# Mamba output projection: the residual added by TensorE in PSUM, the sum copied back by ScalarE

## The diff under test

TensorE starts each of the two accumulations of the output projection with a product of the residual with an identity. ScalarE copies the sum from PSUM over the residual, between the decays of states 7 and 8. VectorE's addition between scans 6 and 7 is gone. The projection also waits for `added` of an earlier quarter.

```diff
+                    if Q > 3:
+                        pe.wait_ge(added.sem, added.at(Q - 3))
                     for m in range(KC):
+                        pe.matmul(ps[:CP, WB + m, :Q4], ident[:CP, :CP], x[:, m, cols(Q % 4)], start=True, stop=False)
                         for j in range(JC):
                             last = pe.matmul(ps[:CP, WB + m, :Q4], w_now[:, j, m * CP:(m + 1) * CP], yz(Q)[:, j, :],
-                                             start=j == 0, stop=j == JC - 1)
+                                             start=False, stop=j == JC - 1)
                     last.then_inc(out_made.sem, 1)
 
-                def add_out(dve, Q):
+                def take_out(act, Q):
                     if not there(Q):
                         return
-                    dve.wait_ge(out_made.sem, out_made.at(Q + 1))
-                    c = cols(Q % 4)
-                    dve.tensor_tensor(x[:, :, c], x[:, :, c], ps[:CP, WB:WB + 2, :Q4], ALU.add).then_inc(added.sem, 1)
+                    act.wait_ge(out_made.sem, out_made.at(Q + 1))
+                    act.activation(x[:, :, cols(Q % 4)], ps[:CP, WB:WB + 2, :Q4], ACT.Copy).then_inc(added.sem, 1)
...
                     @block.scalar
                     def _(act):
-                        for Q in range(-2, QUARTERS):
+                        for Q in range(-2, QUARTERS + 1):
...
                             Norm.square(act, Q + 2)
                             decays(act, Q, 7)
+                            take_out(act, Q - 1)
                             decays(act, Q, 8)
                             Norm.log(act, Q + 2)
                             Norm.exp(act, Q + 2)
...
                     @block.vector
...
                             scan(dve, Q, 5)
                             scan(dve, Q, 6)
-                            add_out(dve, Q - 1)
                             scan(dve, Q, 7)
                             scan(dve, Q, 8)
```

## What the kernel has to compute

```python
def rmsnorm(x, w):
    return x * lax.rsqrt(jnp.mean(x * x, axis=-1, keepdims=True) + EPS) * w

def mamba_layer(x, p):
    in_w, cw, cb, xp_w, dtw, dtb, a_log, dp, ow, nw = p
    h = rmsnorm(x, nw)
    xz = jnp.einsum('blh,ch->blc', h, in_w)
    u, z = jnp.split(xz, 2, axis=-1)
    u = jax.nn.silu(causal_conv(u, cw, cb))
    proj = jnp.einsum('bli,ci->blc', u, xp_w)
    dt_r, Bm, Cm = (proj[..., :R], proj[..., R:R + N], proj[..., R + N:])
    dt = jax.nn.softplus(jnp.einsum('blr,ir->bli', dt_r, dtw) + dtb)
    A = -jnp.exp(a_log)
    y = selective_scan(u, dt, A, Bm, Cm, dp)   # h = exp(dt*A)*h + dt*u*B ; y = sum over states of h*C
    y = y * jax.nn.silu(z)
    return x + jnp.einsum('bli,hi->blh', y, ow)
```

## Baseline

| | |
|---|---|
| measured time, median of 3 | 4489.63 us (4489.12 to 4490.82) |
| profiled execution: own time, span | 4495.26 us, 4493.5 us |
| busy over the span: PE, DVE, ACT, POOL | 4078.9, 3499.5, 2771.2, 2936.4 us |
| the additions touched (line 1758, 64 of them, 96x576) | 751 ns median each, first at 1378.4, last at 4348.4 us |
| matmuls of the output projection (line 1749) | 199.8 us busy in 768 |

### Profiler output for the unedited kernel

The page is one execution under the profiler, slowest core; times in us unless marked ns, Lnnn a source line. Parts: engine busy times, 40 slices in busy tenths (PEclk is TensorE's granted clock), DMA queues, the critical chain, the costliest instruction groups (busy, mean ns, idle before and its releaser), DMA issues. The chain is left out here.

```text
span 4493.5 us, 46256 instructions
## 1 busy us (share of the span) xinstructions
PE 4078.9 (91%) x15540; PEld 2541.0 (57%) x15540; DVE 3499.5 (78%) x3524; ACT 2771.2 (62%) x5175; POOL 2936.4 (65%) x1494
## 2 busy tenths in 40 slices
PE   6879999989869999999999999999999999999978
PEld 3665485778645555555555555555555555555533
DVE  2563342433159999999999999999999999999971
ACT  1341132123247877878877878878778788787741
POOL 1000000000039999999999999999999999999960
PEclk8878978766869999999999999999999999999996
DMA  2001000000022232322322323223223233232210
GB/s 64 1 1 24 8 1 26 1 19 1 1 98 90 104 121 91 125 100 91 135 91 100 125 91 116 110 90 134 91 93 130 92 109 117 90 128 98 85 50 8
DMA packets 51719, 342.64 MB, mean 76 GB/s; under 512 B 19911, under 2 KB 29808, under 8 KB 34908
## 3 DMA queue, kind: packets, MB, share of 16 engines
q1 hardware_dynamic: 51484, 339.69, 20.6%
HBM read 336.42 MB, written 3.24 MB: 76 GB/s over the span
## 5 line engine op out<-in xcount | busy, mean ns | idle before, releaser
L1701 POOL TENSOR_TENSOR m_hid<-m_hid,m_bcs 128x864 f32<-128x864 f32 x1024 | 2039.2, 2016 | 140.5 <-DVE m_hid L1693 74.0
L1693 DVE TENSOR_TENSOR_SCAN m_hid<-ps,m_hid 128x864 f32<-128x864 f32 x1024 | 1950.2, 1941 | 14.8 <-ACT ps L1612 6.2
L1612 ACT ACTIVATE ps<-m_dt,m_a_neg 128x280 f32<-128x280 f32 x3072 | 1339.9, 484 | 493.6 <-DVE m_hid L1693 490.2
L1723 PE MATMUL ps<-m_hid,ident 128*128 128x512 f32 (+1 forms) x4096 | 1591.0, 528 | 7.7 <-POOL m_hid L1701 7.7
L1723 PEld LDWEIGHTS ps<-m_hid,ident 128*128 128x128 f32 x4096 | 771.3, 190 | 684.3 <-issue 515.6
L1679 POOL TENSOR_TENSOR m_hid<-m_dtu,m_bcs 128x864 f32<-128x864 f32 x448 | 896.0, 2018 | 288.2 <-DVE m_dtu L1544 288.2
L277 POOL MEMSET at_v<- 108x2244 f32 x3 | 5.9, 1967 | 825.9 <-POOLq L121 825.9
L1618 PE MATMUL ps<-m_proj,ident 80*128 80x288 f32 x1152 | 373.9, 424 | 99.1 <-DVE m_hid L1659 34.1
L1670 DVE TENSOR_TENSOR m_hid<-m_dtu,ps 128x864 f32<-128x864 f32 x384 | 386.4, 1034 | 4.9 <-PE ps L1618 4.9
L1618 PEld LDWEIGHTS ps<-m_proj,ident 80*128 80x128 f32 x1152 | 199.4, 190 | 270.7 <-issue 220.9
L1463 DVE SCALAR_TENSOR_TENSOR m_cv<-ps,m_w_conv,m_cv 128x280 f32<-128x280 f32 (+2 forms) x576 | 251.5, 492 | 21.3 <-ACT m_cv L1449 16.7
(11 more groups left out here) (258 smaller groups left out, 4456.7 us busy)
## 6 DMA issues: line engine op xcount, KB each, us to landing
m_bcs<-bc_rows SPq DMA_DIRECT2D x128, 2304.0 KB, 11.9
m_w_next<-in_m_w_scan SPq DMA_DIRECT2D x16, 313.5 KB, 9.1
m_w_in<-in_m_w_in SPq DMA_DIRECT2D x16, 288.0 KB, 3.4
m_w_gate<-in_m_w_in SPq DMA_DIRECT2D x16, 288.0 KB, 14.5
patches<-in_patches SPq DMA_DIRECT2D x6, 576.0 KB, 6.6
moe_w<-in_moe_w SPq DMA_DIRECT2D x2, 1296.0 KB, 11.0
f_w<-in_f_w SPq DMA_DIRECT2D x4, 576.0 KB, 4.8
bc_rows<-m_proj SPq DMA_DIRECT2D x64, 36.0 KB, 1.5
```

What stands on the lines that cost most here:

```text
L1612: last = act.activation(d[:, :, 1:], images(dt[:, Q % 2, j, :])[:, :, 1:], ACT.Exp, scale=a_neg[:, j, n:n + 1])
L1693: dve.tensor_tensor_scan(v, wide(DECAY + 2 * (n % 2)), v, 0.0, ALU.mult, ALU.add).then_inc(scanned.sem, 1)
L1701: pool.tensor_tensor(hid[:, n, :, :], hid[:, n, :, :], bc(bcs[:, Q % 2, ST + n:ST + n + 1, :], [128, JC, Q4]), ALU.mult).then_inc(read_out ...
L1723: last = pe.matmul(wide(YB)[:, lo:hi], ident[:, :], v[:, lo:hi], start=False, stop=n == ST - 1, skip_group_check=True)
```

## Timing with the edit

Run time went up by 2.3%.

| | before | after |
|---|---|---|
| median of 4 | 4490.23 us (4489.12 to 4497.97) | 4598.25 us (4595.67 to 4601.87) |
| ratio | | 1.0233, 95% interval 1.0216 to 1.0249 |
| profiled execution: own time, span | 4495.26, 4493.5 us | 4601.87, 4600.1 us |

What follows compares the result with a forecast made beforehand. VectorE, busy 987 of 1000 us, was taken as the bound; ScalarE's lateness of 1.95 - 0.10 - 0.15 = 1.7 us a quarter, times 64, gave 109 us more: 4600 us, slower, range 4560 to 4630.

Steps and rivals of the forecast that it cites:

- VectorE's saved microsecond would not show: Between scan 6 and the next scan: the freed 1.01 us, 65 us over 64 quarters if nothing else waited, is not gained.
- four passes lengthen the projection by 1.04 us: Output projection on TensorE: four more passes at 0.26 us follow 12 passes taking 3.12 us, ending it at 2517.56.
- 1.95 us of lateness of ScalarE at the decays of state 8 shrink to 1.7 us at the product of dt and u: ScalarE from decays 8 to softplus: 1.95 us late, less a 0.10 us gap and 0.15 us slack, delays VectorE's product 1.7 us.
- the path through ScalarE's softplus: ScalarE's logarithm, exponential, table loads and decays 9 and 10 run to the softplus with only a 0.10 us gap.
- nothing is regained behind it: Behind the product of dt and u VectorE is busy without pause, so the 1.7 us stay lost until the next quarter.
- the end of the slack: Softplus ended at 2526.31, VectorE's product of dt and u began at 2526.46: 0.15 us was all the slack.
- The total of 109 us: Whole kernel: 64 quarters, each 1.7 us later, make it 109 us slower.
- some tenths of a microsecond: Once in a layer, ScalarE's copy of the output weights joins the late path and costs some tenths.

## Afterwards

### Why the prediction of a slower kernel was right, and which of its terms were off

**The main cause.** Handing VectorE's addition to TensorE and ScalarE put a wait for the projection into ScalarE's stream, ahead of the decays that VectorE's scan of state 8 needs. In an ordinary quarter (one of the 64 pieces of work, four a layer, that is not the first of its layer) ScalarE stands still for 1.90 us at it; VectorE then waits 1.48 us for the decays of state 8, 0.63 us for the norm's exponential, 0.32 us for the decays of state 9 and 0.40 us for TensorE's rows of B. These 2.83 us are more than what VectorE was spared: 1.01 us that the addition and its wait had taken, and 0.98 us at its product of dt and u, of which more below. The quarter grew from 47.43 to 48.72 us and the kernel went from 4490.23 to 4598.25 us. (Most of what these figures leave open of the 1.29 us is an overlap: back to back, VectorE's next instruction starts 0.08 us before the last one ends, and each wait takes that away too.) The proof: with the copy placed behind the decays of state 8, and not one instruction more or less, the kernel took 4535.97 us, 40 us above the 4496.04 us of the old kernel on the same chip in place of 108. The 40 us come the same way one step on: the copy then holds up the mean of the norm and the row of state 9.

**That VectorE's saved microsecond would not show.** Right. VectorE was busy 987 of 1000 us before and 927 after. The Trainium skill (Perfetto Trace Analysis, Optimizing Scalar/DVE Operations) says that moving an operation to ScalarE may make sense when VectorE is saturated. Here VectorE was saturated and ScalarE busy only 800 of 1000 us, and the move cost 2.3%: what decided was where in ScalarE's order the wait stood, not its free time.

**That four passes lengthen the projection by 1.04 us.** Nearly exact: it went from 3.12 to 4.10 us. Without them, ScalarE's copy kept, the ordinary quarter was 1.01 us shorter. The passes act by their length in the chain and not by filling TensorE, since with all of them and a better order most of the loss was gone.

**That 1.95 us of lateness of ScalarE at the decays of state 8 shrink to 1.7 us at the product of dt and u.** Right up to there: the decays came 1.94 us later and the product started 1.75 us later, both counted from the start of the scan of state 5. The prediction saw only the path through ScalarE's softplus, which ended at 2572.09 us of the span; VectorE's own row of waits for the decays and the norm ended within 0.01 us of it.

**That nothing is regained behind it.** The prediction took VectorE to be busy without pause behind that product and so kept all of the 1.7 us, 64 times. This step failed. The ordinary quarter grew by 1.29 us, not by 1.7. VectorE's product of dt and u had taken 2.04 us before because GpSimd was still at work beside it, for 1.12 us after the product's start; it ended 0.92 us behind GpSimd. Being late, it starts 0.61 us after GpSimd has ended and takes 1.06 us. So the start of that product was never the end of the slack: it could slip by about a microsecond before its end moved. The run that only let GpSimd stop one product earlier in the old kernel showed it: 1.03 us, and 47.43 us a quarter became 46.97. Lengths in between say the same. In the first quarter of a layer of the old kernel GpSimd had 0.64 us to go and the product took 1.56 us; in the changed kernel without the passes with the identity it had, in ordinary quarters, 0.35 us to go and the product took 1.27 us: it ended 0.92 us behind GpSimd each time. The Trainium skill (SBUF — State Buffer, Who interferes with whom) says that a VectorE instruction with two inputs in SBUF contends with a GpSimd instruction that reads SBUF, calls the ports that they share an exclusive lock, and has the order of issue decide who waits; the traces agree, with 2.04 us beside GpSimd and 1.03 to 1.06 alone. Part of this gain was lost again, 0.40 us, because TensorE makes the rows of B only once the softplus is done. The gain is there only once: TensorE's passes with VectorE copying cost 0.50 us a quarter, ScalarE's copy without the passes 0.28 us, and both together 1.29 us, more than the sum of the two.

**The total of 109 us, right by two errors that cancel.** Measured were 108, and that they met is luck. The steady chain gave 88 of them: 45 ordinary quarters of the 61 compared with 1.29 us each and 16 first quarters of a layer with 1.86, in which ScalarE's 0.67 us copy of the output weights adds to the path (I had allowed some tenths of a microsecond and not put them into the sum). The other 20 us I did not foresee: in 19 of 61 quarters TensorE's granted clock fell to 0.50, 1.2 GHz, mostly for 3.4 or 6.8 us, which costs 0.4 to 2.6 us each; before, it stayed at 1.00 from 1500 to 4300 us of the span.

**What stays open.** Why the clock falls. Ahead of one such stretch TensorE was busy for 11.90 of 12.60 us. With the copy behind the decays of state 8, the same passes and 940 of 1000 us busy, the clock stayed at 1.00 from 1400 to 4300 us (changed kernel: 932); without the identity passes TensorE was busy 926 of 1000 us and the clock fell less often than in the changed kernel, in 5 of 61 quarters. So neither the added passes nor the busy share alone explains it. TensorE's wait for the softplus alone does not either: with the copy behind the decays of state 8 it was 17.7 us in the same 1000 and the clock did not fall, in the changed kernel 11.1 us. No run separated the cause.

### What to carry to other kernels

Before moving an operation off a full engine, find the instruction of the receiving engine that will stand behind it and ask when its input is ready: a wait in an in-order stream delays all that follows, and here it cost more than the operation was worth although the receiver had 20% free time. When a chain gets later, look at every instruction on it whose duration depends on a neighbour; one that is stretched by contention absorbs lateness, and is itself worth a look. Place the copy behind whatever the bound engine needs next; here that took back most of the loss, but the kernel was still 40 us slower than with the addition on VectorE.

### What the runs showed of the hardware that was not expected

- A VectorE product of two 128x864 fp32 operands in SBUF takes 1.03 to 1.06 us alone. It takes 2.04, 1.56 or 1.27 us when GpSimd is within an SBUF product that still has 1.12, 0.64 or 0.35 us to go: it ends 0.92 us behind GpSimd. GpSimd's own products stay at 2.02 us.
- Letting GpSimd stop 2 us sooner at this point made the old kernel faster, 4474.15 us in one execution against 4490.8 to 4503.02, though GpSimd then waits 1.49 us instead of 1.00 in each quarter.
- VectorE's copy of 96x576 fp32 from PSUM takes 0.75 us, as long as the addition that also reads SBUF; ScalarE's copy takes 0.65 us.
- TensorE's granted clock fell to 0.50 (1.2 GHz) for 3.4 or 6.8 us at a time in a stage in which TensorE is 93% busy.
